# Value and output biases of per-head attention: a folded row added by GpSimd in place of two bfloat16 matmuls a step

### What is the reference?

```python
def L0_xattn(x, context, Wq, bq, Wk, bk, Wv, bv, Wo, bo):
    q = split_heads(x @ Wq + bq)
    k = split_heads(context @ Wk + bk)
    v = split_heads(context @ Wv + bv)
    attn = softmax(einsum('bhqd,bhkd->bhqk', q, k) / sqrt(16))
    out = einsum('bhqk,bhkd->bhqd', attn, v)
    return merge_heads(out) @ Wo + bo

def L1_attn(x, Wqkv, bqkv, Wout, bout):
    q, k, v = split3(x @ Wqkv.T + bqkv)
    scores = where(causal_window_64, q @ k.T / sqrt(16), -inf)
    return merge_heads(softmax(scores) @ v) @ Wout.T + bout

x = x + L0_xattn(layernorm(x), ctx_768, ...)
...
x = x + L1_attn(layernorm(x), ...)
```

### Which lines change?

The value bias (a column now, two columns of 128) is multiplied once per stage by the output weights, with the output bias row added, into one row that is the same on all partitions. GpSimd adds this row to each tile of x after the tile has been normalised. The two bias matmuls of each step go. VectorE's last sum of a tile now also waits for GpSimd's add, and VectorE's first work of the stage comes after the folded row. The diff without its changes to the tables of bias rows and columns on the host, where "xv" and "av" move from rows to columns:

```diff
@@ softmax_attention
+        value_bias, row_bias = sb("value_bias", [P, KD, P]), sb("row_bias", [P, D])
...
@@ gpsimd
             nc.gpsimd.memset(v1[:], 1.0).then_inc(one_set, 1)
+
+            def add_bias(n):
+
+                pool.wait_ge(xn_ready, n + 1)
+                pool.wait_ge(row_bias_ready, 1)
+                nc.gpsimd.tensor_tensor(row(k.x, n), row(k.x, n), row_bias[:], ALU.add).then_inc(x_biased, 1)
+
             for n in range(N):
                 if not cross and n + 1 < N:
                     after(pool, x_summed, n)
                     gather(n + 1, (n + 1) % 2)
                 hold(pool, mv_ready, n + 1)
                 inverse_root(k, pool, rstd[:], mv[:, 1:2], rstd_steps, n)
+                if n > 0:
+                    add_bias(n - 1)
+            add_bias(N - 1)
             if not cross:
 
                 pool.wait_ge(rstd_steps, 2 * N)
+                pool.wait_ge(x_biased, N)
@@ vector
             nc.vector.tensor_copy(less[:], k.const("row_of").unsqueeze(2).to_broadcast([P, 4, P])).then_inc(
                 less_ready, 1)
+            at = COLS[names[2]][0]
+            nc.vector.tensor_copy(value_bias[:], k.cols[:, at:at + 2].unsqueeze(2).to_broadcast([P, KD, P])).then_inc(
+                value_bias_ready, 1)
             dve.wait_ge(setup, 2)
+            dve.wait_ge(bias_summed, 1)
+            nc.vector.tensor_copy(row_bias[:], p_pv[:, 0:D]).then_inc(row_bias_ready, 1)
...
                     dve.wait_ge(o_ready, n + 1)
+                    dve.wait_ge(x_biased, n + 1)
                     nc.vector.tensor_tensor(row(k.x, n), p_pv[:, 0:D], row(k.x, n), ALU.add).then_inc(x_ready, 1)
@@ tensor
             pe.wait_ge(less_ready, 1)
+
+            pe.wait_ge(value_bias_ready, 1)
+            nc.tensor.matmul(p_pv[:, 0:D], k.ones, k.bias_row(names[3]), start=True, stop=False)
+            for i in range(KD):
+                t = nc.tensor.matmul(p_pv[:, 0:D], value_bias[:, i, :], wo[:, i, :], start=False, stop=i == KD - 1)
+            t.then_inc(bias_summed, 1)
...
                     o = p_kv[:, 0:D]
-                    nc.tensor.matmul(o, k.ones, k.bias_row(names[2]), start=True, stop=False)
                     for i, (chunk, rows) in enumerate(kv_chunks):
-                        t = nc.tensor.matmul(o, in_t[0:rows, chunk, :], wv[0:rows, i, :], start=False,
+                        t = nc.tensor.matmul(o, in_t[0:rows, chunk, :], wv[0:rows, i, :], start=i == 0,
                                              stop=i == KD - 1)
                     t.then_inc(v_ready, 1)
...
                     pe.wait_ge(att_t_copied, n + 1)
                     o = p_pv[:, 0:D]
-                    nc.tensor.matmul(o, k.ones, k.bias_row(names[3]), start=True, stop=False)
                     for i in range(KD):
-                        t = nc.tensor.matmul(o, att_t[:, i, :], wo[:, i, :], start=False, stop=i == KD - 1)
+                        t = nc.tensor.matmul(o, att_t[:, i, :], wo[:, i, :], start=i == 0, stop=i == KD - 1)
                     t.then_inc(o_ready, 1)
```

More of the change, by code:

```diff
@@ L31 @@
 WINDOW = 64
-BIAS_ROWS = [("q0", QH * QK), ("k0", QK), ("v0", D), ("xv", D), ("xo", D), ("gate", E),
-             ("av", D), ("ao", D), ("po", D), ("route", E)]
+BIAS_ROWS = [("q0", QH * QK), ("k0", QK), ("v0", D), ("xo", D), ("gate", E),
+             ("ao", D), ("po", D), ("route", E)]
 BIAS_AT, _n = {}, 0
@@ L46 @@
 for _name, _width in [("kg", 1), ("kb", 1), ("xg", 2), ("xb", 2), ("lg", 2), ("lb", 2), ("qn", 1), ("kn", 1),
-                      ("xq", 2), ("xk", 2), ("aq", 2), ("ak", 2), ("fg", 2), ("fb", 2), ("bng", 2), ("bnb", 2), ("bnm", 2), ("bnv", 2)]:
+                      ("xq", 2), ("xk", 2), ("xv", 2), ("aq", 2), ("ak", 2), ("av", 2), ("fg", 2), ("fb", 2), ("bng", 2), ("bnb", 2), ("bnm", 2), ("bnv", 2)]:
     COLS[_name] = (sum(w for _, w in COLS.values()), _width)
@@ L634, in softmax_attention @@
         o_ready, x_ready = sem("o_ready"), sem("x_ready")
+        value_bias_ready, bias_summed, row_bias_ready, x_biased = (
+            sem("value_bias_ready"), sem("bias_summed"), sem("row_bias_ready"), sem("x_biased"))
         names = ("xq", "xk", "xv", "xo") if cross else ("aq", "ak", "av", "ao")
@@ L1830, in lay_out @@
     rows = {"q0": a[l0 + "bq"], "k0": a[l0 + "bk"], "v0": a[l0 + "bv"],
-            "xv": a["L0_xattn_bv"], "xo": a["L0_xattn_bo"], "gate": a["L0_ffn_gate_b"], "av": bqkv[2 * D:], "ao": a[l1 + "bout"], "po": a["L1_xattn_bo"],
+            "xo": a["L0_xattn_bo"], "gate": a["L0_ffn_gate_b"], "ao": a[l1 + "bout"], "po": a["L1_xattn_bo"],
             "route": a["L1_ffn_br"]}
@@ L1842, in lay_out @@
                "qn": np.concatenate([a[p + "qn_g"]] * 2),
-               "xq": a["L0_xattn_bq"], "xk": a["L0_xattn_bk"], "aq": bqkv[0:D], "ak": bqkv[D:2 * D],
+               "xq": a["L0_xattn_bq"], "xk": a["L0_xattn_bk"], "xv": a["L0_xattn_bv"],
+               "aq": bqkv[0:D], "ak": bqkv[D:2 * D], "av": bqkv[2 * D:],
                "kn": np.concatenate([a[p + "kn_g"]] * 2), "fg": a[f + "ln_g"], "fb": a[f + "ln_b"],
```

### What does the profiler show before the change?

One profiled execution on the slowest core, in us unless ns is written; L12 is line 12 of the kernel. 1 busy time (PEld: TensorE's weight loads), 2 busy tenths in 40 slices (PEclk: granted clock), 3 DMA queues, 4 the chain that ended last, 5 costly groups with the idle time before them and its releaser, 6 DMA issues. The chain is left out here.

```text
span 1036.9 us, 22896 instructions
## 1 busy us (share of the span) xinstructions
PE 878.5 (85%) x7703; PEld 656.1 (63%) x7704; DVE 553.9 (53%) x1405; ACT 392.3 (38%) x1108; POOL 265.7 (26%) x422
## 2 busy tenths in 40 slices
PE   3888855999999733999999499999995699999985
PEld 1444424777777633999999367777773356666663
DVE  2999972555555431343433245545541467777762
ACT  0444430544444410222121033334331366677752
POOL 1666641000000342000000211111102345444421
PEclk9999975999999655999999789999996799999996
DMA  5795003000000011111112400000000000000000
GB/s 171 247 402 193 15 21 102 9 14 8 8 11 1 1 36 66 36 36 35 35 35 66 142 16 12 17 10 10 5 1 16 5 9 12 19 20 18 14 11 31
DMA packets 37873, 49.78 MB, mean 48 GB/s; under 512 B 4853, under 2 KB 32405, under 8 KB 37689
## 3 DMA queue, kind: packets, MB, share of 16 engines
q1 hardware_dynamic: 34312, 40.07, 11.4%
q0 software_dynamic: 2640, 7.21, 2.1%
q10 hardware_dynamic: 864, 1.76, 0.5%
HBM read 36.69 MB, written 12.34 MB: 47 GB/s over the span
## 5 line engine op out<-in xcount | busy, mean ns | idle before, releaser
L763 DVE TENSOR_REDUCE a_smax<-a_p_s 128x4 f32<-128x512 f32 x128 | 81.9, 682 | 55.4 <-PE a_p_s L874 55.4
L771 DVE TENSOR_SCALAR a_q_t<-a_p_q,constants,a_q_bias 128x128 f32<-128x128 f32 x128 | 43.7, 404 | 101.3 <-PE a_p_q L828 101.3
L701 ACT ACTIVATE a_prob<-a_p_s 128x512 f32<-128x512 f32 x128 | 66.1, 602 | 69.0 <-PE a_p_s L937 69.0
L1266 PEld LDWEIGHTS e_p_h<-e_xs_t,e_w_now 128*128 128x128 f32 x736 | 88.0, 196 | 2.0 <-issue 0.9
L1266 PE MATMUL e_p_h<-e_xs_t,e_w_now 128*128 128x128 f32 x736 | 88.2, 279 | 0.5 <-ACT e_xs_t L1183 0.5
L1252 PE MATMUL e_p_y<-w,e_hidden_t 128*128 x368 | 83.2, 379 | 0.0
L170 POOL TENSOR_SCALAR a_rstd<-a_mv 128x1 f32<-128x1 f32 x32 | 6.1, 191 | 274.3 <-DVE a_mv L786 274.3
L1252 PEld LDWEIGHTS e_p_y<-w,e_hidden_t 128*128 128x128 f32 x368 | 68.1, 190 | 8.6
L1188 ACT ACTIVATE e_hidden_t<-e_p_h,e_b_now 128x128 f32<-128x128 f32 x92 | 26.3, 369 | 112.3 <-PE e_p_h L1266 112.3
L1204 DVE TENSOR_SCALAR e_hidden_t<-e_p_h,e_b_now 128x128 f32<-128x128 f32 x92 | 25.9, 345 | 74.1 <-PE e_p_h L1266 74.1
L525 PE MATMUL l_p_q<-l_wq,l_xn_t 128*128 128x512 f32 x128 | 62.4, 611 | 0.0
(11 more groups left out here) (260 smaller groups left out, 2006.3 us busy)
## 6 DMA issues: line engine op xcount, KB each, us to landing
w<-in_w_w SPq DMA_DIRECT2D x16, 1024.0 KB, 12.4
tokens_by_expert<-l_zero SPq DMA_DIRECT2D x23, 128.0 KB, 3.2
e_xs<-tokens_by_expert SPq DMA_DIRECT2D x23, 128.0 KB, 2.0
experts_output<-e_y POOLq DMA_DIRECT2D x23, 128.0 KB, 2.0
x<-in_x_seq SPq DMA_DIRECT2D x4, 512.0 KB, 5.3
x_by_sequence<-x SPq DMA_DIRECT2D x16, 128.0 KB, 1.7
x<-x_by_sequence SPq DMA_DIRECT2D x4, 512.0 KB, 6.1
out<-p_result SPq DMA_DIRECT2D x16, 128.0 KB, 1.7
```

What stands on the lines that cost most here:

```text
L701: nc.scalar.activation(prob[:, i, :], p_s[i][:], ACT.Exp).then_inc(exp_ready, 1)
L763: nc.vector.tensor_reduce(smax[:, i, 0:4], halves(p_s[i][:]), AX.X, ALU.max).then_inc(max_ready, 1)
L771: t = nc.vector.tensor_scalar(q_t[:, half, parity], p_q[:, half * P:(half + 1) * P], k.const("parity")[:, parity:parity + 1], q_bias[:, ha ...
L1266: t = nc.tensor.matmul(o, w1_now[:, s, i, j * P:(j + 1) * P], xs_t[:, i, :], start=i == 0, stop=i == KD - 1)
```

### How long did it take before?

| | |
|---|---|
| median of three runs | 1032.15 us (1028.32 to 1033.52) |
| the profiled execution | 1038.58 us, span 1036.9 us |
| busy: TensorE, its weight loads, VectorE, ScalarE, GpSimd | 85%, 63%, 53%, 38%, 26% |
| 200 to 330 us (softmax attention, layer 0) | TensorE busy 129.63 of 130 us, granted clock 1.00 |
| 680 to 760 us (softmax attention, layer 1) | TensorE busy 78.27 of 80 us, granted clock 1.00 |
| step to step, layer 0 (the output bias's matmul at 263.15, then at 273.69) | 10.54 us |
| step to step, layer 1 (that matmul at 615.24, then, eight steps later, at 707.52) | 11.54 us |
| VectorE's wait for a transfer before the first statistics, layer 0; before the first sum, layer 1 | 3.39 us; 5.60 us |
| VectorE's copy into the mask operand `less`, layer 0 (GpSimd's memset beside it); layer 1 (no memset beside it) | 0.54 us; 0.36 us |
| GpSimd's idle time before the inverse root, in a step of layer 0 | 9.71 us |

### Faster or slower?

The edit hardly moved the run time (-0.32%).

The changed kernel takes 1031.2 us (median of 20 runs, 1027.1 to 1035.32) against 1034.97 us for the kernel before in the same runs (20 runs, 1028.32 to 1038.06). The ratio is 0.9968 with a 95% interval from 0.9954 to 0.9982: 3.3 us less (1034.97 x 0.0032), between 1.9 and 4.8 us. The forecast was 3.35 us less (1032.15 to 1028.8).

What follows compares the result with a forecast made beforehand. TensorE was taken to bound both attention stages. From 1032.15 us, 3.2 us (layer 0) and 0.4 us (layer 1) were subtracted and 0.3 us added for the fold, giving 1028.8 us; range 1023.5 to 1033.5 us.

Steps and rivals of the forecast that it cites:

- A matmul costs the distance to the next start: On TensorE, each removed bias matmul costs 0.11 us to the next start, not its printed 0.27 to 0.28 us.
- the ceiling of 7.0 us: The most to be had on TensorE: 32 steps x 2 bias matmuls x 0.11 us.
- In layer 0 both matmuls pay, 0.2 us a step: Layer 0's weight load after the output projection can come 0.2 us sooner, so 16 x 0.2 = 3.2 us less.
- the slack before VectorE's maxima: Layer 0: maxima end at 274.23, the weight load needing them starts at 274.47, so it can come 0.2 us sooner.
- Layer 1 gains next to nothing because VectorE's maxima hold TensorE: Layer 1's weight load after the output projection already waits for the maxima: 0 to 0.05 us a step, 0.4 in all.
- GpSimd's add and the fold are hidden: GpSimd's add, about 0.77 us a step, fits its idle 9 us; folding at stage start runs during VectorE's transfer wait.
- The 0.3 us charged for the fold: Cost charged for folding at the start of a stage, where VectorE waits 3.39 us (layer 0) and 5.60 us (layer 1).
- The slower side, GpSimd slowing VectorE's chain: GpSimd's add slows VectorE's maxima by a third of 0.77 us in 32 steps: 1040 us; slower by over 0.5%: 0.08.

### Why was the prediction right in size and wrong in its reasons?

**The main cause: only the value bias's matmul was worth its time, and only in the 16 steps of layer 0.** Two bfloat16 matmuls of 0.11 us each went from every step. With the value bias's matmul removed alone, the step of layer 0 fell from 10.54 to 10.44 us, and that of layer 1 stayed at 11.54. With the output bias's matmul removed alone the steps fell from 10.54 to 10.52 and from 11.54 to 11.51 us. Both together give 10.41 and 11.51 us, that is 0.13 and 0.03 us a step. From the second to the last step of layer 0 the kernel needs 145.71 instead of 147.58 us, and over the 15 steps of layer 1 172.60 instead of 172.92, 2.2 us in all. The first step of layer 0, which holds TensorE's granted clock going from 0.50 to 1.00, went from 12.54 to 11.84 us; as it took from 11.84 to 12.54 us over all kernels profiled, with 12.16 in one without any part of the change, its share isn't known. The measured gain is 3.3 us with an interval from 1.9 to 4.8, and 2.2 lies in it. A second stretch of which the change's share isn't known is the filling of the pipeline in layer 1, from the transposition of the first normalised tile to the first transposition of the maxima: 12.17 us before and 10.44 us after. TensorE's granted clock went from 0.50 (1.2 GHz) to 1.00 (2.4 GHz) 9 to 10 us into it in both kernels profiled without a part of the change, and 4 to 6 us into it in the six with one. So the steady steps account for 2.2 of the 3.3 us, and what makes up the rest is open.

**A matmul costs the distance to the next start: right.** 0.11 us instead of the printed 0.27 was the right price for time on TensorE: it is what the step of layer 0 lost in most steps without the value bias's matmul. It gave the ceiling of 7.0 us and kept the forecast small.

**In layer 0 both matmuls pay, 0.2 us a step: wrong in one of the two.** The forecast took the slack before VectorE's maxima as the only thing that could spoil the gain. The output bias's matmul failed for another reason. It stood behind a wait for ScalarE's copy, for which the weight loads stood idle 0.29 us, and while it streamed, the first float32 weights of the projection were being loaded. Without it that load is bare: the first float32 matmul takes 483 instead of 379 ns, and the stretch from the end of the wait to the next group is 0.97 instead of 0.99 us. With either bias matmul removed alone the two savings are 0.10 and 0.02 us, about what both together save (0.13), so nothing caps them jointly. So 16 x 0.2 = 3.2 us was in truth 16 x 0.13 = 2.1 us. The Trainium skill, page "TensorE: Matmul & The Clock Gate", Part 2 ("Step-by-step: what each phase is for"), says that the weights of the next matmul load while the current one runs; the trace agrees, with a load of 0.73 to 0.74 us for four weights hidden but for the first. The section "LDWEIGHTS (loading the stationary operand)" of the same page of the Trainium skill puts a load of 128 columns at 128 / 1.2 = 107 ns (an estimate by that page). The trace prints 186 to 190 ns for each of these float32 loads and 0.10 us for a bfloat16 one; the uncovered load made its matmul 483 - 379 = 104 ns longer, so not all of the printed load shows.

**Layer 1 gains next to nothing because VectorE's maxima hold TensorE: right number, wrong wait.** In one step of the kernel before, the maxima ended at 708.36 us and the weight load that needs them began at 708.41, which looked like a wait. But with each reduction shortened from 0.68 to 0.42 us, the steps stay at 11.54 us in the kernel before and at 11.51 us in the changed one: the load comes sooner (0.77 instead of 0.89 us behind the start of the output bias's matmul) and the matmul behind it does not (0.98 and 0.99 us), so the maxima hold no steady step. What holds is another product of the same engine, earlier in the step, the normalised attention output that the next transposes need. The weight load's wait for it grew from 0.26 to 0.38 us a step, by about the matmul that was taken away, and the way from the value projection's start to these transposes stayed (0.98 us with the bias matmul, 0.97 us without). With the reciprocal left out, so that this output comes 0.29 us sooner, the step of layer 1 falls from 11.51 to 11.37 us, and the wait is gone. (The kernel before wasn't run without the reciprocal.) In layer 0 TensorE has more to do between the same two points (1.22 instead of 1.03 us for the value projection), so it arrives behind VectorE's output (1.15 us from the value projection's start to the transposes, where that output is ready after 0.91 us), and the same edit leaves 10.41 us as it was.

**GpSimd's add and the fold are hidden: right.** The add takes 0.72 us (0.77 forecast) once a step. With both bias matmuls removed and neither add nor fold in their place the steps are 10.41 and 11.51 us, the same to 0.01 us, and the ratio to before is 0.9975 (0.9951 to 0.9998) against 0.9968 (0.9954 to 0.9982). The 0.3 us charged for the fold did not show: in the changed kernel VectorE had stored the folded row and still waited for its data, 0.67 us in layer 0 and 2.71 in layer 1, where it had waited 3.39 and 5.60 us before:

```profile
159.56 0.42 DVE L771 COPY a_row_bias<-a_p_pv 128x256 f32<-128x256 f32 x1 [2.34 <-PE a_p_pv L846]
160.65 0.43 DVE L802 BATCH_NORM_STATS2 a_stats<-x 128x6 f32<-128x256 f32 x1 [0.67 <-DMA x<-x_by_sequence]
...
583.41 0.43 DVE L798 TENSOR_TENSOR x<-a_moe,x 128x256 f32<-128x256 f32 x1 [2.71 <-DMA a_moe<-experts_output,slot_of_token]
```

**The slower side, GpSimd slowing VectorE's chain: it did not happen.** The add does run beside the first reduction of a step (266.49 to 267.21 against a start at 267.05), and the reductions keep their mean of 683 ns, the same as with no add at all. So the forecast of 3.35 us less came within 0.1 us of the measured 3.3 us partly by luck: an overrated layer 0 (by 1.1 us) was made up for by a fold charged 0.3 us too much and by whatever the stretches outside the steady steps gave.

### What carries over to other kernels?

Before you remove a small matmul, ask what it covers: the first matmul behind a wait hides the weight load of the one after it, and taking it away only uncovers that load. Of two things that end at the same moment, the trace doesn't tell which one holds; shorten one of them and look at the step. And price such a change by the steady step in a trace, where 0.02 us is seen, since the whole times of this kernel vary by some 10 us from run to run; read the first steps of each stage apart, as here a clock that rose at another moment moved the filling of one stage by 1.7 us, where all steady steps together gained 2.2.

### What was not expected of the hardware?

Once at the start of each layer, GpSimd's add ran beside VectorE's normalisation of the next tile, which reads and writes SBUF. The normalisation took 0.81 us there in layer 0 and 0.82 us in layer 1, against a median of 0.405 us over the 32 tiles:

```profile
164.38 0.72 POOL L687 TENSOR_TENSOR x<-x,a_row_bias 128x256 f32<-128x256 f32 x1
...
164.45 0.81 DVE L825 TENSOR_SCALAR a_xn<-x,a_mv,a_rstd 128x256 f32<-128x256 f32 x1 [1.04 <-POOL a_rstd L172]
...
588.24 0.72 POOL L687 TENSOR_TENSOR x<-x,a_row_bias 128x256 f32<-128x256 f32 x1
588.30 0.82 DVE L825 TENSOR_SCALAR a_xn<-x,a_mv,a_rstd 128x256 f32<-128x256 f32 x1 [1.04 <-POOL a_rstd L172]
```

The same two normalisations take 0.80 to 0.82 us in all five kernels with the add. Without it, in the kernel with both bias matmuls removed and nothing in their place, they take 0.41 and 0.47 us, as in the kernel before. So the add is what nearly doubles them. The reductions beside the same add, which read PSUM, were not touched.

The Trainium skill, page "SBUF — State Buffer", section "Terms", says that VectorE and GpSimd share a pair of SBUF ports which one instruction holds to its end, while the other is blocked. The trace agrees in direction but not in the amount: the normalisation ends at 165.26, 0.16 us behind the add's end at 165.10, where one that had been blocked until then would have its 0.405 us still ahead of it. In the steady steps of the changed kernel the normalisation keeps its 0.40 to 0.41 us. In layer 0 the way from the transposition of the first normalised tile to the first transposition of the maxima takes 12.56 us with the add and 12.57 us before, so it cost nothing there.

The other surprise is how nearly the bias matmul and the open weight load pay each other out: about 0.11 us of TensorE's time against 0.10 us of load.
